# Feed forward of a vision-token network: the down-projection in rounded operands with head and rest

**Trace summary.** The page is one execution under the profiler, slowest core; times in us unless marked ns, Lnnn a source line. Parts: engine busy times, 40 slices in busy tenths (PEclk is TensorE's granted clock), DMA queues, the critical chain, the costliest instruction groups (busy, mean ns, idle before and its releaser), DMA issues. The chain is left out here.

```text
span 4228.9 us, 72124 instructions
## 1 busy us (share of the span) xinstructions
PE 3318.0 (78%) x17496; PEld 2652.6 (63%) x17496; DVE 2588.8 (61%) x8484; ACT 1143.0 (27%) x3219; POOL 1667.7 (39%) x2163
## 2 busy tenths in 40 slices
PE   8966314888888888888887888888378888888897
PEld 8942103555555555565564787878267777777776
DVE  1134567998888888889954356666344444444443
ACT  0023102333333333333332455454111111111111
POOL 1023101333333333333443367766634444434434
PEclk9975556998999999989999899999599999999999
DMA  6645200000000000000011133332333333333333
GB/s 232 262 151 152 83 0 7 19 20 19 19 19 19 19 19 18 19 18 20 19 26 47 50 95 84 97 88 76 88 66 62 53 67 63 66 53 52 57 54 47
DMA packets 215487, 256.35 MB, mean 61 GB/s; under 512 B 44625, under 2 KB 192114, under 8 KB 214322
## 3 DMA queue, kind: packets, MB, share of 16 engines
q1 hardware_dynamic: 114241, 113.95, 9.8%
q0 software_dynamic: 51200, 64.02, 9.1%
q10 hardware_dynamic: 49937, 77.23, 5.3%
HBM read 116.77 MB, written 140.41 MB: 61 GB/s over the span
## 5 line engine op out<-in xcount | busy, mean ns | idle before, releaser
L1616 POOL DMA_INDIRECT out_rows<-ex_ans,ex_token x256 | 398.6, 1557 | 640.0 <-DVE ex_ans L1704 527.5
L1662 ACT ACTIVATE ex_sil<-ex_bank 128x512 f32<-128x512 f32 x256 | 153.2, 599 | 1013.4 <-PE ex_bank L1731 1013.4
L1681 DVE TENSOR_TENSOR ex_ht<-ex_sil,ex_bank 128x512 f32<-128x512 f32 x256 | 175.9, 687 | 336.4 <-ACT ex_sil L1662 336.4
L891 DVE SCALAR_TENSOR_TENSOR mx_cv<-mx_vb,mx_cw,mx_cv 128x120 f32<-128x120 f32 x1008 | 348.0, 353 | 0.7
L1743 PE MATMUL ex_bank<-ex_w,ex_ht 128*128 128x192 f32 x2048 | 342.9, 326 | 0.0
L1743 PEld LDWEIGHTS ex_bank<-ex_w,ex_ht 128*128 128x128 f32 x2048 | 336.0, 190 | 4.9
L1089 PE MATMUL mx_bank<-mx_ident,mx_ring 96*120 96x96 f32 x840 | 120.2, 282 | 248.2 <-DVE mx_t L860 245.0
L851 DVE TENSOR_SCALAR mx_t<-mx_ring,mx_n 96x122 f32 (+1 forms) x840 | 266.1, 317 | 79.3 <-DVE mx_ring L855 28.6
L855 DVE SCALAR_TENSOR_TENSOR mx_ring<-mx_z,mx_d,mx_ring (+1 forms) x840 | 289.5, 345 | 38.9 <-DVE mx_z L853 28.8
L853 DVE SCALAR_TENSOR_TENSOR mx_z<-mx_z,mx_s,mx_t 96x122 f32 (+1 forms) x840 | 286.7, 341 | 38.0 <-DVE mx_t L851 17.1
L751 ACT ACTIVATE mx_vt<-mx_cv 128x360 f32<-128x360 f32 x112 | 56.3, 503 | 801.4 <-DVE mx_cv L891 801.4
(11 more groups left out here) (236 smaller groups left out, 8121.7 us busy)
## 6 DMA issues: line engine op xcount, KB each, us to landing
slots<-tk_empty ACTq DMA_DIRECT2D x8, 4224.0 KB, 13.8
ex_z<-slots SPq DMA_DIRECT2D x64, 528.0 KB, 3.5
nm_h<-h_rows SPq DMA_DIRECT2D x28, 360.0 KB, 4.2
x_rows<-nm_x ACTq DMA_DIRECT2D x28, 360.0 KB, 4.7
x_t<-nm_xts ACTq DMA_DIRECT2D x28, 360.0 KB, 5.2
mx_xts<-x_t SPq DMA_DIRECT2D x112, 90.0 KB, 2.4
mx_xin<-x_rows SPq DMA_DIRECT2D x112, 90.0 KB, 1.9
x_rows<-mx_x ACTq DMA_DIRECT2D x112, 90.0 KB, 1.7
```

Of the source, the lines that this page charges most:

```text
L891: ins = eng.scalar_tensor_tensor(cv[:, p, f, :], vb[:, p, f, tap:tap + L], cw[:, f, tap:tap + 1], cv[:, p, f, :], ALU.mult, ALU.add)
L1616: eng.indirect_dma_start(out=out[:, :], out_offset=IndirectOffsetOnAxis(ap=token[:, p, j:j + 1], axis=0), in_=ans[:, p, j, :], in_offset=N ...
```

**Starting point.**

| what | value |
| --- | --- |
| median of 3 runs | 4232.52 us (4216.37 to 4241.12) |
| the profiled execution, its span | 4230.73 us, 4228.9 us |
| granted TensorE clock, mean of the span | 0.892 |
| down-projection matmuls (L1466): first start, last start | 2348.7 us, 2969.6 us |
| instructions of it, busy on TensorE | 1344, 248.6 us |
| 2400 to 2940 us: PE busy | 466.58 us (86%) |
| the same stretch: VectorE, ScalarE, GpSimd busy | 326.07, 279.76, 368.30 us (60%, 52%, 68%) |
| the same stretch: granted clock | 0.93 |
| rounding the experts' weights on GpSimd (L1609), 128x2048 | 1908 ns each |
| scatter of rows on GpSimd (L1253), each | 1014 ns, 224 of them |

**Reference program.**

```python
def _rmsnorm(x, w, eps=1e-06):
    return x * jax.lax.rsqrt(jnp.mean(x * x, axis=-1, keepdims=True) + eps) * w
...
x = x + _mixer(_rmsnorm(x, norm1_w), w_in, conv_w, w_bc, D_skip, w_out)
h = _rmsnorm(x, norm2_w)
return x + (jax.nn.gelu(h @ ff_w1 + ff_b1) @ ff_w2 + ff_b2)
```

**Modification.** The GELU's output is split into a head and a rest, as the up-projection's operand already is: GpSimd copies it rounded (`gelu_head`), VectorE subtracts (`gelu_rest`), both for the group of one slot ago. The weights are split once, with head and rest side by side. The down-projection then uses, for each row tile and each 128 hidden numbers, one rounded matmul of the head with head and rest of the weights (384 columns) and one of the rest with the head of the weights (192 columns). A row tile now needs a bank of its own; the two banks take turns, and the third row tile waits until the first has been added. VectorE adds the two halves of a bank in two instructions for each row tile.

```diff
+        gts = [sb(f"gt_{n}", [128, 2, NF, GW], F32R) for n in ("head", "rest")]
+        w2s = sb("w2_head_rest", [128, NF, 2, D], F32R)
...
 # sync: the store
-                    eng.wait_ge(e["h2"], done(g))
+                    eng.wait_ge(e["lower"], done(GT4 * g + GT4 - 1))
...
 # gpsimd
-                    eng.wait_ge(e["h2"], done(g - 2))
+                    eng.wait_ge(e["lower"], done(GT4 * (g - 2) + GT4 - 1))
...
+                def gelu_head(g, p, i):
+                    eng.wait_ge(e["down"], done(GT4 * (g - 2) + GT4 - 1))
+                    for f in range(NF):
+                        eng.wait_ge(e["gelu"], done(NF * g + f))
+                        settle(eng, sp.settled)
+                        eng.tensor_copy(gts[0][:, p, f, :], gt[:, p, f, :]).then_inc(e["gt_head"], 1)
...
-                turns(eng, NG, [(0, scale), (2, norm), (5, scatter)])
+                turns(eng, NG, [(0, scale), (2, norm), (1, gelu_head), (5, scatter)])
...
 # scalar
                 def gelu(g, p, i):
-                    eng.wait_ge(e["down"], done(2 * (g - 2) + 1))
+                    eng.wait_ge(e["gt_rest"], done(g - 2))
...
 # vector
-                eng.wait_ge(s_w, 5)
+                eng.tensor_copy(w2s[:, :, 0, :], w2[:, :, :]).then_inc(s_w, 1)
+                eng.wait_ge(s_w, 6)
+                rest(eng, w2s[:, :, 1, :], w2[:, :, :], w2s[:, :, 0, :]).then_inc(s_w, 1)
                 rest(eng, w1s[1][:, :, :], w1[:, :, :], w1s[0][:, :, :]).then_inc(s_w, 1)
...
-                    for j in range(2):
-                        eng.wait_ge(e["down"], done(2 * g + j))
-                        ins = eng.tensor_tensor(h2[:, p, 2 * j:2 * j + 2, :], bank[4 + j][0:L, 0:2 * D].rearrange("t (j d) -> t j d", j=2),
-                                                hx[:, p, 2 * j:2 * j + 2, :], ALU.add)
...
+                    for j in range(GT4):
+                        at = GT4 * g + j
+                        o, to = bank[4 + j % 2], h2[:, p, j, :]
+                        eng.wait_ge(e["down"], done(at))
+                        eng.tensor_tensor(to, o[0:L, 0:D], hx[:, p, j, :], ALU.add).then_inc(s_half, 1)
+                        eng.wait_ge(s_half, at + 1)
+                        eng.tensor_tensor(to, o[0:L, D:2 * D], to, ALU.add).then_inc(e["lower"], 1)
...
+                def gelu_rest(g, p, i):
+                    eng.wait_ge(e["down"], done(GT4 * (g - 2) + GT4 - 1))
+                    for f in range(NF):
+                        eng.wait_ge(e["gt_head"], done(NF * g + f))
+                        ins = rest(eng, gts[1][:, p, f, :], gt[:, p, f, :], gts[0][:, p, f, :])
+                    ins.then_inc(e["gt_rest"], 1)
+
-                turns(eng, NG, [(3, centred), (1, xt_rest), (4, choose), (2, total), (5, places)], peeled=2)
+                turns(eng, NG, [(3, centred), (1, xt_rest), (4, choose), (2, total), (5, places), (1, gelu_rest)], peeled=2)
...
 # tensor
                 def down(g, p, i):
-                    eng.wait_ge(e["gelu"], done(NF * g + NF - 1))
-                    eng.wait_ge(e["h2"], done(g - 1))
+                    eng.wait_ge(e["gt_rest"], done(g))
                     for j in range(GT4):
-                        o = bank[4 + j // 2][0:L, D * (j % 2):D * (j % 2) + D]
+                        eng.wait_ge(e["lower"], done(GT4 * g + j - 2))
+                        o, at = bank[4 + j % 2], slice(L * j, L * j + L)
                         for f in range(NF):
-                            ins = eng.matmul(o, gt[:, p, f, L * j:L * j + L], w2[:, f, :], start=(f == 0), stop=(f == NF - 1))
-                        if j % 2:
-                            ins.then_inc(e["down"], 1)
+                            eng.matmul(o[0:L, 0:2 * D], gts[0][:, p, f, at], w2s[:, f, :, :].rearrange("k t d -> k (t d)"),
+                                       start=(f == 0), stop=False)
+                            ins = eng.matmul(o[0:L, 0:D], gts[1][:, p, f, at], w2s[:, f, 0, :], start=False, stop=(f == NF - 1))
+                        ins.then_inc(e["down"], 1)
```

More of the change, by code:

```diff
@@ L1174, in feed_forward @@
         s_unscale, s_extra = sem("unscale"), sem("extra_link")
-        s_st, s_choose, s_place = sem("st_link"), sem("choose_link"), sem("place_link")
-        names = ("ss", "r", "xr", "xt_mm", "xt_head", "xt", "up", "gelu", "down", "hx", "h2", "stats", "q", "x3", "x3t_mm", "x3t",
+        s_half, s_st, s_choose, s_place = sem("total_half"), sem("st_link"), sem("choose_link"), sem("place_link")
+        names = ("ss", "r", "xr", "xt_mm", "xt_head", "xt", "up", "gelu", "gt_head", "gt_rest", "down", "lower", "hx", "stats", "q", "x3", "x3t_mm", "x3t",
                  "z", "lmm", "both", "count", "sidx", "tanh")
@@ L1332, in total @@
                     eng.wait_ge(s_store[p], AHEAD + 16 * i)
-                    for j in range(2):
-                        eng.wait_ge(e["down"], done(2 * g + j))
-                        ins = eng.tensor_tensor(h2[:, p, 2 * j:2 * j + 2, :], bank[4 + j][0:L, 0:2 * D].rearrange("t (j d) -> t j d", j=2),
-                                                hx[:, p, 2 * j:2 * j + 2, :], ALU.add)
[L1337 to L1342, removed]
+                    for j in range(GT4):
[5 more added lines that the diff above has]
+                        eng.tensor_tensor(to, o[0:L, D:2 * D], to, ALU.add).then_inc(e["lower"], 1)
+                    eng.wait_ge(e["lower"], done(GT4 * g + GT4 - 1))
                     eng.wait_ge(e["q"], done(g - 2))
-                    link = chain(eng, s_st, (1 + GT4) * g + 1, settled=sp.settled)
+                    link = chain(eng, s_st, GT4 * g, settled=sp.settled)
                     for j in range(GT4):
@@ L1426, in _ @@
                 eng.wait_ge(s_const, 16 * 14)
-                eng.wait_ge(s_w, 6)
+                eng.wait_ge(s_w, 8)
                 def transposed(src, dst):
```

**Outcome.** Slower: a run takes 2.3% more time than it did.

The changed kernel takes 4325.85 us (4320.67 to 4326.67, 4 runs) where the kernel before takes 4228.11 us (4216.37 to 4241.12): ratio 1.0228, 95% interval 1.0195 to 1.0261, so 98 us slower. The forecast was 4290 us.

A forecast was written before the change was run, and what follows sets the result against it. VectorE's list up to the first addition, with TensorE waiting for a bank, was to bound the feed forward: 28 x 2.0 us is 56 us, plus about 3 us preparing weights, gives 4292 us; predicted 4290, range 4235 to 4345.

The forecast's parts named there:

- The rounded matmuls' own cost: Down-projection on TensorE: 24 pairs, 384 columns about 0.18 us and 192 about 0.1, some 6.8 us a group.
- What they save: Down-projection on TensorE: 6.8 us a group where 9.1 are spent, freeing 2.3 us a group, 64 us in all.
- The saving turns into a wait for the bank: Inside the down-projection: the third row tile waits for the first tile's addition, so each group takes 2.0 us more.
- VectorE's list: VectorE from the down-projection's end: place arithmetic 9.9 us, rests 4.0, centred 1.6, xt_rest with choose 4.9, first addition 0.8: 21.2.
- the 56 us forecast for the loop: Feed forward loop: period 24.7 us instead of 22.7, so 28 groups times 2.0 us more.
- The other side: Down-projection: if choose comes early enough, TensorE never waits, 64 us are kept, about 4175 us; faster by over 0.5%: 0.14.
- Preparing the weights: Preparing the weights for the down-projection: about 3 us added to the total.

**Why the direction was right and the size too small.**

The main cause of the 98 us is a new wait inside the down-projection: a row tile now fills a PSUM bank, two banks take turns, and the third tile waits until VectorE has added the first, which it does only after choosing the experts. In the kernel before, with this part of the change alone (two banks in turn, everything else in float32 as it was), the time rose by 78 us, ratio 1.0184 (1.0155 to 1.0212). In the changed kernel TensorE stands 3.26, 1.57 and 0.79 us there in three groups that follow one another. The head and rest of the activation are a second cause that lies beside the first: with a bank for each row tile, leaving them out shortened the stretch from the first to the last down-projection matmul by 61 us (681.2 to 619.8); with two banks in turn, by 1.5 us (712.0 to 710.5).

**The rounded matmuls' own cost: right at full clock.** The prediction took 0.28 us for a pair and 6.8 us a group; the trace has 0.28 us a pair, and 24 pairs without a wait take 6.8 us.

**What they save: taken too high.** The prediction set 2.3 us a group, 64 us in all, against 9.1 us for the 48 float32 instructions. That came from a group that ran in part at half clock. In a group at full clock the 48 take 7.8 us, so the like-for-like saving is 1.0 us a group, some 30 us.

**The saving turns into a wait for the bank: right.** The first addition was forecast 21.2 us after the end of the previous down-projection and was done at 22.4; the third tile starts 0.05 us later.

**VectorE's list, with the rests in it, as the chain to the first addition: right for this kernel, but not the only chain.** The prediction put 4.0 us of rests into the list and let VectorE run through it without a pause. So it does: it waits in no group but the first two ahead of the rest of the turned rows (xt_rest), and in the group measured above it begins that 16.65 us after the end of the down-projection. But with the rests left out the kernel took 4344 us, with the heads left out 4345 and without both 4342, none faster than the 4326 us of the full change. Without the rests VectorE waits 1.79 us for ScalarE's rounded rows and begins xt_rest at 16.63 us. These rows come by a loop of their own, for which the prediction had no term: end of the down-projection, ScalarE's copies and the up-projection with GELU, the scaled rows, their turning and copying. In the changed kernel they are ready at 15.1 us where the up-projection runs at full clock, 1.6 us before VectorE, and at 16.6 where it runs in part at half clock. Without the rests it does so in 19 of 21 groups, with them in 10 of 21. So the busy chain had one beside it that was nearly as long, and a lower clock made it just as long.

**The size: VectorE's list was summed too short.** A period of 24.7 us was forecast, 21.2 to the first addition and 3.5 for the last two row tiles; it is 26.0. The first addition comes 1.2 us later than forecast. In the same group the place arithmetic ends 10.8 us after the end of the down-projection (forecast 9.9), the six rests take 4.6 us (forecast 4.0) and centring takes 1.2 (forecast 1.6). The first two are what GpSimd's heads cost VectorE: with the heads left out the rests begin at 9.9 us and take 3.5. Over 28 groups the 1.2 us are 34 us, about the difference between the 56 us forecast for the loop and the 91 measured.

**The clock: not in the sum, and the smaller part of the miss.** In 7 of the 24 groups with a wait for the bank the last two tiles take 5.0 us instead of 3.4, as six of their twelve pairs take 0.52 us and not 0.28: the ratio of TensorE's two levels, 1.2 and 2.4 GHz. That is 11 us. (The 34 and the 11 are more than the 35 that are missing, as the groups at both ends of the loop have shorter periods, 23.5 to 25.6 us.) In the other groups no such pairs lie behind the wait; where they lie ahead of it they shorten it and cost nothing. The mean granted clock of the feed forward fell from 0.93 to 0.87. The Trainium skill ("TensorE: Matmul & The Clock Gate", A second HAM failure mode: psum-queue depth-cycling) describes a kernel in which small idle times between groups of matmuls, from cycling through PSUM banks, make the clock swing between its two levels. The trace agrees that the clock swings more with the bank waits (0.87 against 0.93), but it swings in the kernel before as well, which has none of them: 4 of 24 of its up-projections run in part at half clock.

**The other side, 4175 us if TensorE never waits for a bank: also wrong.** With a bank for each row tile the changed kernel took 4292 us, ratio 1.0161 (1.0134 to 1.0188), 34 us less than with two. The wait ahead of xt_rest is gone in most groups and at most 1.55 us in the others, and six rests take 5.4 us, not the 4.0 of the sum, after 1.05 us of waiting for the first head. GpSimd, forecast to stay just below the period, is busy 409 of 500 us, and about half of the rest are the gaps of 0.3 us between its scatters; its heads delay the scatters, and ScalarE waits for these ahead of GELU in 14 of 23 groups, up to 3.6 us (21.0 us together, 8.7 without heads and rests). Without heads and rests, with four banks, the loop took 619.8 us, where the kernel before takes 620.9. Two groups of it that stay at full clock have a period of 20.4 us; in the kernel before 11 of 24 groups have 21.4 to 21.6, so there the saving is whole. Over all groups that begin between 2400 and 2960 us the down-projection is 0.9 us shorter than before (7.8 against 8.7 us on average), but it starts 1.2 us later (15.3 against 14.1 us behind the last one). Of that, 0.9 us goes with the clock, as 17 of 24 up-projections run in part at half clock, where 4 of 24 do before, and each of these delays what follows by 1.6 us; and 0.4 us a group is ScalarE's waiting for scatters. (Shorter groups at both ends bring the loop back to the 619.8 us.) That TensorE's lighter work lets its clock fall is how the two traces read; no run held the clock and changed the work alone.

**Preparing the weights.** About 3 us were forecast; the first down-projection of the changed kernel starts 6.4 us later than before, but in the kernel with four banks, which prepares the same, at the same time as before (2348.6 us). So this term was not resolved.

**What to carry to other kernels.**

Before packing a wider result into PSUM, follow who reads the bank and what stands ahead of that read in the reader's in-order list: a tile that waits for a bank waits for all of that list. When the list is summed, take the durations from a stretch in which the other engines do what they will do afterwards; here the same list up to the end of the rests took 2.0 us a group more beside the new casts than without them (15.4 against 13.4 us). Take the price of work that is removed from a stretch at the clock that it will have; here a group in part at half clock made a saving of 1.0 us look like 2.3. And an idle engine is not proof that its load is harmless, nor is a full one proof that its load costs: look for the second chain of nearly the same length, which shows only when the work is taken away.

**What the runs showed of the hardware.**

GpSimd's cast and VectorE's subtraction of the same tiles slow each other. A cast of 128x480 takes 0.58 us where VectorE's rests are left out (six in 3.45 us) and 1.01 (median) in the changed kernel; the subtraction of two operands in SBUF takes 0.65 where the heads are left out (six in 3.50 us) and 1.03 in the changed kernel. Each of these two runs leaves four columns of the other engine's part. xt_rest, a subtraction with one operand in PSUM, stays at 0.64 to 0.66, but it runs beside the scatters and not beside the casts.

```profile
L133 DVE TENSOR_TENSOR ff_gt_rest<-ff_gt,ff_gt_head x168: 642/1029/1066, 2346.5 to 3057.8; 128x480 fp32r<-128x480 f32 x168
L1237 POOL CAST ff_gt_head<-ff_gt x168: 575/1007/1081, 2345.8 to 3056.4; 128x480 fp32r<-128x480 f32 x168
```

Tiny operations of VectorE suffer as well: the copy of 120x4 at L1429 took 511 ns on average in the stretch 2400 to 2940 us, where the same copy took 172 ns in the kernel before and 0.17 us without the heads. With two banks in turn, taking either side away brought no time back (4344 and 4345 us against 4326), as ScalarE's rows then came just as late. The Trainium skill ("SBUF — State Buffer", SBUF: two separate sides) says that VectorE with two SBUF inputs and a GpSimd operation that reads SBUF exclude each other for a whole instruction. The durations above agree in part. Each engine holds up the other, but six casts and six subtractions together span 6.23 us in the group shown above (2605.36 to 2611.59), where they would take 6.95 one after the other (3.45 and 3.50). For a four-column copy, which has one input, that section's other case, a two-port mode, would be the one; no run here tells the two apart.
